# A four-stage tower on one core: units in twos, reordered loads, and a scan whose late sums change engine

## The diff under test

Five things are done together.

1. Loads: the first input goes out first, and the decay tiles directly behind the four q and k weights. Seven small weights move from SyncE's queue to ScalarE's; the routed table and the expert weights w1 and w2 (some 4 MB) are issued after the last decay tile has landed. TensorE folds the weights after the q and k products instead of before them.
2. Token mixing and, from expert 10 on, the expert stage are issued in twos, so that matmuls of one kind stand beside each other.
3. In the scan, the late `dt` sum and `u` product go from GpSimd (eight pieces of 256) to VectorE (four pieces of 512), and the late split of B is put at other states.
4. VectorE's second drive is put ahead of `sel_rest(1)`, the rest of the second selection.
5. The four banks of the convolution and of z are laid out so that one SiLU covers both sequences (128 x 1024 where there were two of 128 x 512), and the selection of one column half waits for that half alone.

```diff
+GROUPED = 10
-LOW_LATE = (5, 7)
-U_LATE = (7, 8, 11, 12)
+DT_LATE, U_LATE, LOW_LATE = (3, 3), (7, 12), (11, 13)
...
 # SyncE
+            sp.dma_start(xT[:, :], i["x_first"]).then_inc(sem["x_loaded"], 16)
             sp.wait_ge(zeroed, 1)
             for dst, src in [(wq_bd[0:D, 0:D], i["wq"]), (wq_bd[D:P, D:P], i["wq"]),
-                             (wk_bd[0:D, 0:D], i["wk"]), (wk_bd[D:P, D:P], i["wk"]),
-                             (vec[:, :], i["vec"]), (rows[:, :], i["rows"]),
-                             (wvT[:, :], i["wvT"]), (wo_tok[:, :], i["wo_tok"]),
-                             (sel_dt[:, :], i["sel_dt"]), (dt_wT[:, :], i["dt_wT"]), (consts[:, :], i["consts"])]:
-                sp.dma_start(dst, src).then_inc(mix_loaded, 16)
-            sp.dma_start(xT[:, :], i["x_first"]).then_inc(sem["x_loaded"], 16)
-            sp.wait_ge(zeroed, 2)
+                             (wk_bd[0:D, 0:D], i["wk"]), (wk_bd[D:P, D:P], i["wk"])]:
+                sp.dma_start(dst, src).then_inc(qk_loaded, 16)
             for s in range(NT):
                 sp.dma_start(decayT[:, s, :], i["decayT"][:, s, :]).then_inc(decay_loaded[s], 16)
+            sp.wait_ge(zeroed, 2)
...
 # GpSimd, in the scan
-                    if k in U_LATE:
-                        c = U_LATE.index(k)
-                        cols = slice(c * NCH, (c + 1) * NCH)
-                        pool.wait_ge(sem["dt_ln"], at(pair, "dt_ln", 2))
-                        pool.tensor_tensor(dt[:, 1, cols], dt_pos(1)[:, cols], dt_neg(1)[:, cols],
-                                           ALU.add).then_inc(sem["dt_late"], 1)
-                        pool.wait_ge(sem["dt_late"], at(pair, "dt_late", c + 1))
-                        pool.tensor_tensor(u[:, 1, cols], dt[:, 1, cols], xc[:, 1, cols],
-                                           ALU.mult).then_inc(sem["u_late"], 1)
...
 # TensorE, token mixing
-                for n in range(UNITS):
-                    c, s = divmod(n, NT)
-                    if n + 2 < UNITS:
-                        scores(n + 2)
...
+                for n in range(0, UNITS, 2):
+                    for k in (n + 2, n + 3):
+                        if k < UNITS:
+                            scores(k)
+                    values(n)
+                    values(n + 1)
...
 # TensorE, convolution, z, selection
-                            m = mm(ps[:, 2 * g + c, :], in_x[half, lag, :],
+                            m = mm(ps[:, 2 * c + g, :], in_x[half, lag, :],
...
+                    pe.wait_ge(sem["h0_ready"], at(pair, "h0_ready", NC))
...
-                        m = mm(ps[:, 4 + 2 * g + c, :], in_z[half, :], h[0][half, c * CH:(c + 1) * CH],
+                        m = mm(ps[:, 4 + 2 * c + g, :], in_z[half, :], h[0][half, c * CH:(c + 1) * CH],
...
-                    pe.wait_ge(sem["xc_ready"], at(pair, "xc_ready", 2 * NC))
...
+                        pe.wait_ge(sem["xc_ready"], at(pair, "xc_ready", c + 1))
...
 # TensorE, experts
-                for j in range(FFN_UNITS + 1):
-                    if j + LEAD < FFN_UNITS:
-                        first(j + LEAD)
-                    if j < FFN_UNITS:
-                        second(j)
...
+                for j in range(GROUPED):
+                    first(j + LEAD)
+                    second(j)
...
+                for j in range(GROUPED, FFN_UNITS, 2):
+                    if j + LEAD < FFN_UNITS:
+                        first(j + LEAD)
+                    second(j)
+                    second(j + 1)
+                    if j + LEAD + 1 < FFN_UNITS:
+                        first(j + LEAD + 1)
...
+                    expert_out(j - 1)
+                    expert_out(j)
...
 # ScalarE
+            def large_loads():
+                act.wait_ge(decay_loaded[NT - 1], 16)
+                for dst, src in [(wsT, i["wsT"]), (table, i["table"])]:
+                    act.dma_start(dst, src).then_inc(table_loaded, 16)
...
-                    for g in range(2):
-                        act.activation(xc[:, g, cols], ps[:, 2 * g + c, :], ACT.Silu, bias=v("conv_b"))\
-                           .then_inc(sem["xc_ready"], 1)
+                    act.activation(xc[:, :, cols], ps[:, 2 * c:2 * c + 2, :], ACT.Silu, bias=v("conv_b"))\
+                       .then_inc(sem["xc_ready"], 1)
...
 # VectorE, in the scan
                 drive(0)
                 scan(0)
+                drive(1)
                 sel_rest(1)
-                drive(1)
                 for k in range(1, 2 * NS):
+                    for c in range(NC):
+                        cols = slice(c * CH, (c + 1) * CH)
+                        if k == DT_LATE[c]:
+                            dve.wait_ge(sem["dt_ln"], at(pair, "dt_ln", 2))
+                            dve.tensor_tensor(dt[:, 1, cols], dt_pos(1)[:, cols], dt_neg(1)[:, cols],
+                                              ALU.add).then_inc(sem["dt_late"], 1)
+                        if k == U_LATE[c]:
+                            dve.wait_ge(sem["dt_late"], at(pair, "dt_late", c + 1))
+                            dve.tensor_tensor(u[:, 1, cols], dt[:, 1, cols], xc[:, 1, cols],
+                                              ALU.mult).then_inc(sem["u_late"], 1)
+                        if k == LOW_LATE[c]:
+                            dve.wait_ge(sem["mid_late"], at(pair, "mid_late", 1))
+                            split_low(1, cols)
                     if k + 1 < 2 * NS:
                         drive(k + 1)
                     scan(k)
-                    if k in LOW_LATE:
-                        c = LOW_LATE.index(k)
-                        dve.wait_ge(sem["mid_late"], at(pair, "mid_late", 1))
-                        split_low(1, slice(c * CH, (c + 1) * CH))
```

More of the change, by code:

```diff
@@ L68 @@
     y_pos=NC, y_neg=NC, h0_ready=NC,
-    xin_ps=NC, z_ps=NC, z_ready=2 * NC, xc_ready=2 * NC, sel_ps=2, dt_ps=2, sel_hi=2, sel_read=2, sel_split=1 + NC,
-    dt_read=2, dt_exp=2, dt_ln=2, dt_ready=1, dt_late=NN, mid_late=1, u_ready=1, u_late=NN,
+    xin_ps=NC, z_ps=NC, z_ready=NC, xc_ready=NC, sel_ps=2, dt_ps=2, sel_hi=2, sel_read=2, sel_split=1 + NC,
+    dt_read=2, dt_exp=2, dt_ln=2, dt_ready=1, dt_late=NC, mid_late=1, u_ready=1, u_late=NC,
     b_ps=2 * NS, dA_ready=2 * NS, dbu_ready=2 * NS - len(POOL_DRIVES), b_copied=len(POOL_DRIVES),
@@ L104, in build_tower @@
         mix_loaded = ctx.enter_context(nc.semaphore("mix_loaded"))
+        qk_loaded = ctx.enter_context(nc.semaphore("qk_loaded"))
         decay_loaded = [ctx.enter_context(nc.semaphore(f"decay_loaded{s}")) for s in range(NT)]
@@ L496, in _ @@
                         if j >= NS:
-                            pool.wait_ge(sem["u_late"], at(pair, "u_late", NN))
+                            pool.wait_ge(sem["u_late"], at(pair, "u_late", NC))
                         n_ = POOL_DRIVES.index(j) + 1
@@ L514, in _, with folds @@
         def _(pe):
[L515 to L521, removed]
+            def folds():
+                pe.wait_ge(mix_loaded, 16 * MIX_LOADS)
+                pe.matmul(ps[0:D, 4, 0:D], wvT[:, :], wo_tok[:, :], start=True, stop=True)
+                pe.matmul(ps[D:P, 4, 0:D], wvT[:, :], wo_tok[:, :], start=True, stop=True)
+                pe.matmul(ps[:, 5, 0:D], v("bv")[0:D].to_broadcast([D, P]), wo_tok[:, :], start=True, stop=True)
+                pe.matmul(ps[:, 6, 0:2], centre, vec[:, VEC["b_proj"]:VEC["b_proj"] + 2], start=True, stop=True)
+                pe.matmul(ps[:, 7, 0:E], sel_dt[:, :], dt_wT[:, :], start=True, stop=True).then_inc(fold_ps, 1)
+            pe.wait_ge(qk_loaded, 16 * 4)
             for pair in range(PAIRS):
@@ L541, in _ @@
                         .then_inc(sem["k_ps"], 1)
+                if pair == 0:
+                    folds()
                 pe.wait_ge(fold_sb, 1)
@@ L564, in _, with values @@
                 scores(1)
-                for n in range(UNITS):
+                def values(n):
                     c, s = divmod(n, NT)
-                    if n + 2 < UNITS:
-                        scores(n + 2)
                     pe.wait_ge(sem["masked"], at(pair, "masked", n + 1))
@@ L595, in _ @@
                 for g in range(2):
-                    pe.wait_ge(sem["xc_ready"], at(pair, "xc_ready", 2 * NC))
                     if g:
-                        pe.wait_ge(sem["z_ready"], at(pair, "z_ready", 2 * NC))
+                        pe.wait_ge(sem["z_ready"], at(pair, "z_ready", NC))
                     for c in range(NC):
+                        pe.wait_ge(sem["xc_ready"], at(pair, "xc_ready", c + 1))
                         m = mm(ps[:, SEL_BANK[g] + c, :], selT[:, :], xc[:, g, c * CH:(c + 1) * CH], start=True, stop=True)
                     m.then_inc(sem["sel_ps"], 1)
+                    if g == 0:
+                        pe.wait_ge(sem["xc_ready"], at(pair, "xc_ready", NC))
                     for c in range(NC):
@@ L760, in _ @@
                 spread_gate(1)
-                for j in range(FFN_UNITS + 1):
```

(66 more changed lines are left out.)

## What the kernel has to compute

```python
# token mixing, T = 1024
scores = (x @ Wq + bq) @ (x @ Wk + bk).T
y = ((d_gamma * scores) @ (x @ Wv + bv)) @ Wo + bo
h = where(y >= 0, y, prelu_a * y)
# selective scan, E = 128 channels, N = 16 states
xin, z = split(h @ in_proj.T); xc = silu(causal_conv4(xin) + conv_b)
dt_in, Bm, Cm = split(xc @ sel_w.T)
dt = softplus(dt_in @ dt_w.T + dt_b)
s_t = exp(dt_t * A) * s_{t-1} + dt_t * Bm_t * xc_t        # per channel and state
h = layernorm(h + ((sum_n s * Cm + D * xc) * silu(z)) @ out_w.T)
# 16 experts, the best two by gate, all computed and weighted
h = layernorm(h + sum_e gate_e * ((silu(h @ w1_e) * (h @ w2_e)) @ w3_e))
h = layernorm(h + window_attention(h))                    # windows of 64, 8 heads
h = layernorm(h + routed_mlp(h))                          # one expert per sequence, 2 layers
```

## The kernel as it stood

| | |
|---|---|
| time, median of 3 runs | 1457.11 us (1455.63 to 1458.35) |
| the profiled execution's own time, its span | 1452.33 us, 1450.5 us |
| TensorE busy | 1233.5 us (85%) |
| VectorE busy | 969.0 us (67%) |
| ScalarE busy | 620.3 us (43%) |
| GpSimd busy | 470.8 us (32%) |
| chain that ended last, by engine | PE 56%, DVE 13%, POOL 10%, ACT 9%, issue 6%, DMA 4% |
| mean granted TensorE clock | 0.95 of full |

### Profiler output for the unedited kernel

The page is one execution under the profiler, slowest core; times in us unless marked ns, Lnnn a source line. Parts: engine busy times, 40 slices in busy tenths (PEclk is TensorE's granted clock), DMA queues, the critical chain, the costliest instruction groups (busy, mean ns, idle before and its releaser), DMA issues.

```text
span 1450.5 us, 17104 instructions
## 1 busy us (share of the span) xinstructions
PE 1233.5 (85%) x6098; PEld 496.1 (34%) x6098; DVE 969.0 (67%) x982; ACT 620.3 (43%) x883; POOL 470.8 (32%) x253
## 2 busy tenths in 40 slices
PE   6957799997995778999798678999889676999986
PEld 2213233235532223333542223332453232333354
DVE  2499865664549996566455899567646599856663
ACT  0263443346335344344625443533551644353365
POOL 3249830013006991002200799000210099700040
PEclk9979999999997999999999799999999889999999
DMA  8334411230003441232001344023200134302310
GB/s 237 118 122 140 161 59 61 88 85 5 15 8 127 157 147 44 71 93 74 2 15 47 116 151 154 15 91 94 54 1 15 61 131 164 111 29 82 89 39 15
DMA packets 58916, 119.40 MB, mean 82 GB/s; under 512 B 9779, under 2 KB 27091, under 8 KB 58323
## 3 DMA queue, kind: packets, MB, share of 16 engines
q1 hardware_dynamic: 58226, 113.99, 24.6%
q10 hardware_dynamic: 608, 4.34, 1.0%
HBM read 113.04 MB, written 5.26 MB: 82 GB/s over the span
## 4 chain that ended last, share of the span: by engine, by line
PE 56%; DVE 13%; POOL 10%; ACT 9%; issue 6%; DMA 4%; SPq 1%; POOLq 0%; DVEq 0%; ACTq 0%
PE ps L713 9%; PE ps L690 8%; PE ps L705 8%; DVE scratch L1239 6%; POOL scratch L492 6%; PE ps L573 4%; PE ps L559 4%; PE ps L642 4%; DVE scratch L1228 3%; PE ps L874 2%; PE ps L620 2%; PE ps L586 2%; DMA scratch<-c_rows 2%; DMA decayT<-in_decayT 2%; ACT work L1002 1%
## 5 line engine op out<-in xcount | busy, mean ns | idle before, releaser
L492 POOL TENSOR_TENSOR scratch<-scratch 128x1024 f32<-128x1024 f32 x124 | 291.5, 2371 | 335.4 <-DVE scratch L1239 335.4
L642 PE MATMUL ps<-scratch,consts 128*128 128x512 f32 x512 | 257.3, 636 | 15.6 <-POOL scratch L492 15.3
L506 POOL TENSOR_TENSOR scratch<-scratch,rmax 128x1024 f32<-128x1024 f32 x32 | 60.9, 1904 | 553.7 <-DVE rmax L1350 549.1
L992 ACT ACTIVATE ps<-steps,vec 128x1024 f32<-128x1024 f32 x128 | 143.0, 1117 | 195.2 <-DVE scratch L1239 193.2
L1239 DVE TENSOR_TENSOR_SCAN scratch<-ps,scratch 128x1024 f32<-128x1024 f32 x100 | 225.5, 2278 | 0.5
L1275 DVE TENSOR_TENSOR scratch<-scratch,ps 128x1024 f32<-128x1024 f32 x108 | 131.9, 1221 | 112.9 <-issue 77.7
L620 PE MATMUL ps<-bc,pick 128*128 128x512 bf16 x256 | 86.2, 422 | 119.6 <-DVE scratch L1228 76.7
L1038 ACT ACTIVATE scratch<-ps 128x1024 f32<-128x1024 f32 x108 | 108.9, 1023 | 163.5 <-PE ps L690 163.5
L642 PEld LDWEIGHTS ps<-scratch,consts 128*128 128x128 f32 x512 | 101.6, 204 | 135.9 <-issue 92.1
L690 PE MATMUL ps<-h_odd,w 64*128 64x512 f32 x512 | 142.4, 643 | 3.8 <-ACT scratch L1038 3.8
L1228 DVE TENSOR_TENSOR scratch<-steps,ps 128x1024 f32<-128x1024 f32 x100 | 122.1, 1221 | 35.1 <-PE ps L620 29.2
(11 more groups left out here) (201 smaller groups left out, 1550.0 us busy)
## 6 DMA issues: line engine op xcount, KB each, us to landing
scratch<-c_rows SPq DMA_DIRECT2D x128, 512.0 KB, 3.7
xc<-gate_rows SPq DMA_DIRECT2D x96, 128.0 KB, 3.0
zs<-gate_rows SPq DMA_DIRECT2D x96, 128.0 KB, 3.0
steps<-routed_table SPq DMA_DIRECT2D x128, 64.5 KB, 1.9
decayT<-in_decayT SPq DMA_DIRECT2D x8, 512.0 KB, 17.2
work<-in_table ACTq DMA_DIRECT2D x1, 2064.0 KB, 14.2
routed_table<-work SPq DMA_DIRECT2D x1, 2064.0 KB, 8.0
w<-in_w ACTq DMA_DIRECT2D x4, 512.0 KB, 21.1
```

Source lines behind the costliest of these rows:

```text
L492: pool.tensor_tensor(hc_slot(k), hs_slot(k), c_slot(k), ALU.mult).then_inc(sem["hc_ready"], 1)
L642: m = mm(ps[:, 6 + c, :], ident, hc_slot(k)[:, c * CH:(c + 1) * CH], start=(n == 0), stop=(n == NS - 1))
L992: act.activation(banks(dA_bank(k)), dt[:, k // NS, :], ACT.Exp, scale=v("A", k % NS))\
```

## Forecast, written ahead of the run

Bounds: VectorE's wait for decay tiles at the start, TensorE's changes of kind in token mixing and experts, VectorE in the scan. Terms -8, -11, -15, -9 and -2 make -45, from 1457.1 to 1412 us; range 1396 to 1430 us.

## Measured

The kernel now needs 1.4% less time.

The changed kernel takes 1436.47 us (median of 4 runs, 1431.94 to 1438.48) against 1456.37 us before (4 runs): a ratio of 0.9858, with a 95% interval of 0.9830 to 0.9885. It is faster by about 20 us, not by the 45 that were forecast. The profiled execution took 1437.85 us, with a span of 1436.0 us where the kernel before had 1450.5: the two profiled executions differ by 14.5 us, the medians by 20.

What follows compares the result with a forecast made beforehand.

Steps and rivals of the forecast that it cites:

- VectorE's late pieces cost two passes of about 1.22 us, and these fall into gaps: Scan: VectorE takes on two passes of about 1.22 us in pieces, which fall into gaps like a 1.21 us one.
- A midway stall of about 3 us behind GpSimd's late pieces would shrink: Midway in the scan: GpSimd sheds the late work, so the stall of about 3 us behind its pieces shrinks.
- the 9 forecast: Scan as a whole: pieces in gaps, smaller midway stall and earlier drive give net 2.3 us a pair, -9 us.
- The start, -8 us: Start: inputs no longer queue behind eleven loads and the mask's stall for a decay tile goes, -8 us.
- The shares, 3 and 5 us: Start: masks begin some 3 us earlier, and the 5 us stall of VectorE's mask for a decay tile goes.
- The drive ahead of the rest of the selection, 1.1 us a pair: Scan: VectorE's drive put ahead of the selection hides about 1.1 us a pair.
- Token mixing in twos, 2.9 us a pair: Token mixing: twos halve TensorE's changes of kind, 8 x 0.36 = 2.9 us a pair, -11 us over four pairs.
- Experts in twos, 3.7 us a pair: Expert stage: eleven groups of two save about 0.35 us each, 3.7 us a pair, -15 us in all.
- Wide SiLUs and the earlier selection, 0.6 us a pair: SiLUs and selection: wide SiLUs and the earlier selection save 0.6 us a pair, -2 us in all.

## Afterwards

### Why the prediction was wrong

The forecast was 1412 us (1396 to 1430), 45 us less; measured were 1436.5, 20 us less. The main cause of what was measured is that two large effects go against each other: TensorE's units in twos and a start without the wait for decay tiles take some 27 us away, and VectorE's four late pieces (a sum and a product for either column half, moved there from GpSimd) put 20 back into the scan, because they have both operands in SBUF and take turns with GpSimd's passes there. With the pieces alone put back on GpSimd the kernel took 1407.1 us, 29 less than the changed kernel: 20 of these are the first half of the scan, and most of the rest lies in stretches behind it, which ran at a higher granted clock.

- **The step that failed: VectorE's late pieces cost two passes of about 1.22 us, and these fall into gaps.** Both the price and the overlap were wrong. The four pieces took 0.67, 2.84, 2.72 and 1.26 us, 7.5 us a pair instead of the some 2.5 that were reckoned, and the first 16 states rose from 58.5 to 62.9 us in each pair (17 us in all) instead of falling. With the pieces on GpSimd they took 57.9 us. With GpSimd made to wait until the first three pieces were done, the pieces took 0.67 us each, the first 16 states 59.9 us and the kernel 1419.3. That is still 2.0 us a pair above the 57.9, with VectorE busy for 57.7 us of it instead of 54.8, so even then the work fell into gaps only in part. The passes from which the price was taken read one operand from PSUM; those ran undisturbed beside GpSimd at 1.22 us. The rows to read were the other ones: VectorE's split of B, with two SBUF operands, took 0.69 us ahead of a GpSimd pass and up to 1.13 behind one, in the trace of before.
- **A midway stall of about 3 us behind GpSimd's late pieces would shrink.** The second 16 states did fall, from 52.8 to 51.3 us on average. But with the pieces back on GpSimd they stayed at 51.4 us: the stall was not theirs. With the selection ahead of the second drive again they took 51.2, so it was not that order either. Among the changes inside the scan the split of B at other states is left; it was not tried alone, and the cause stays open. That the scan with the pieces on GpSimd gives some 8 us over four pairs, close to the 9 forecast, is luck: the forecast had it from work that GpSimd sheds.
- **The start, -8 us.** The size held: 0.5 us earlier masks and 7.9 us less in the first pair's token mixing, beyond what every pair gained. The shares, 3 and 5 us, did not, so the sum came out by luck. The masks gained little, as the value products had to wait for the folds of the weights and then ran at a granted clock of 0.53 (nearly all of it at the lower level, 1.2 GHz, after TensorE had stood idle for 1.12 us): they took 3.60 us instead of 1.95. The token mixing gained more, as VectorE had stood there twice for a decay tile, 4.17 and 5.20 us. No run undid the loads alone; this is read from the two traces.
- **The drive ahead of the rest of the selection, 1.1 us a pair.** Right: from the first scan to the second it took 5.8 us instead of 7.1, and 7.1 again with the old order put back.
- **Token mixing in twos, 2.9 us a pair.** Right: 29.8 to 26.8 us. About 0.6 us a pair of it was given back ahead of the first SiLU (5.1 to 5.7 us), where two units of values instead of one now stand behind the last pair of masks. With single units again the stretch took 29.8 us. The Trainium skill ("TensorEngine Tiling (Array Packing)", section "Key Properties") says that a change of the tiling mode drains TensorE. The trace agrees with a price for each change: eight rounds saved, with two changes each, gave 3.0 us.
- **Experts in twos, 3.7 us a pair.** Only seven of the eleven groups gained: experts 11 to 24 fell by 2.5 us a pair (0.35 a group, as reckoned), but the last eight, which have no first product left to fill in, took 20.0 us instead of 19.8, with TensorE idle for 1.05 us in place of 0.36. Over four pairs that is -9, not -15.
- **Wide SiLUs and the earlier selection, 0.6 us a pair.** Right in size: the stretch from the first SiLU to the first scan went from 17.6 to 17.1 us in three pairs and to 17.4 in the second, 1.8 us in all.
- **Not reckoned: the granted clock.** The routed layers, untouched, took 5.4 us more over four pairs; in the second pair 23.9 us at 0.90 instead of 22.0 us at 1.00. That the same stretch took 23.6 us at 0.93 in the first pair of the kernel before shows that this was no cost of the code in it.

Over four pairs, the terms read from the two traces are: start and token mixing -18 net (-8.4, -12.0, +2.4), experts -9, scan +11 (+17 and -6), SiLUs -2, stretches at another clock +3. That makes -15, against the spans' 1436.0 - 1450.5 = -14.5. Without the pieces' 20 the scan's +11 would be -9. The medians of the runs lie 20 us apart; the 5 us between the two differences are not explained by this sum.

### What to carry to other kernels

Before work is moved to an engine, take its price from an instruction that reads from the same memories and runs beside the same neighbours, not from one of the same shape: look for the spread of durations of one instruction, and at what the other engines did when it was long. When VectorE and GpSimd both read SBUF, either keep a VectorE pass with two SBUF operands away from GpSimd's passes or leave the work on GpSimd; a wait on the engine that has slack can be a gain. Grouping TensorE's work by kind paid only as long as there was other TensorE work between a product and the matmul that needs it.

### What the runs showed of the hardware

- A VectorE pass of 128x512 with both operands in SBUF ended 0.54 us after the GpSimd pass that it met, however long it had waited: 0.67 us alone, up to 2.84 us behind a GpSimd pass. An instruction on only 32 partitions waited as long (2.62 us instead of 0.69). The pass behind it on GpSimd grew from 2.35 to 2.80 us. Who started first decided: a VectorE piece that started 0.25 us ahead of a GpSimd pass took its 0.67 us, and the GpSimd pass took 2.63. VectorE's passes with one operand in PSUM stayed at 1.22 us.
- The granted clock moved stretches that the change does not touch: the one from the end of the scan to the first expert product took 26.7 us at 1.00 (all of it at 2.4 GHz) and 28.3 us at 0.94 (a part of it at 1.2 GHz), in two pairs of one execution, with the same code. In the changed kernel, with the pieces on VectorE, the first half of the scan ran at 0.78 to 0.79, with TensorE waiting for VectorE, and with them on GpSimd at 0.82 to 0.83. But with the pieces on VectorE and TensorE's units one at a time again it ran at 0.82 in two pairs and at 0.78 in two, so the pieces alone do not set it; what sets the clock of the stretches behind it was not isolated.
